# Statistics of four of the eight tiles in the last turn of a feed-forward: bn_stats on VectorE becomes two passes with row sums on ScalarE

### What is the reference?

```python
def _layernorm(x, axis=-1, eps=1e-05):
    m = jnp.mean(x, axis=axis, keepdims=True)
    v = jnp.var(x, axis=axis, keepdims=True)
    return (x - m) / jnp.sqrt(v + eps)
...
    def _L0_ffn_ref(x, w_gate, s_gate, w_up, s_up, w_down, s_down):
        g = jnp.einsum('th,ih->ti', xt, w_gate.astype(x.dtype)) * s_gate
        u = jnp.einsum('th,ih->ti', xt, w_up.astype(x.dtype)) * s_up
        h = jax.nn.silu(g) * u
        out = jnp.einsum('ti,hi->th', h, w_down.astype(x.dtype)) * s_down
        return out.reshape(orig_shape)
...
    x = _layernorm(x + _L0_ffn_ref(x, L0_ffn_w_gate, ...), axis=-1)
    return x
```

### What does the change do?

The mean and variance of tiles 0 to 3 are no longer made by DVE. ACT reads each of these tiles twice: once with Identity and a row sum (`accum_out`), once with Square, the negative mean as bias and a row sum; the elements themselves go to PSUM, into a bank of `GU` that is no longer used. POOL makes the negative mean from the first sum, between the two passes, and scale and shift from the second sum. The row sum of tile 0 stands in ACT's order ahead of the gate of the last half of the tokens, the other passes behind it, and the normalisation of a tile stands behind the first pass of the tile two further on. DVE goes from scaling and gating straight to the product of tile 4. Tiles 4 to 7 keep `bn_stats`.

```diff
+        sum_ready, mean_ready, squares_ready = (sem(f"f_{n}") for n in ("sum_ready", "mean_ready", "squares_ready"))
+        ON_SCALAR = NT // 2
+        spare = GU[0]
...
+                order(pool.memset(per_column[:, :], 1.0 / D))
+                order(pool.memset(minus_per_column[:, :], -1.0 / D))
...
+                def minus_mean(t):
+                    pool.wait_ge(sum_ready, t + 1)
+                    pool.tensor_tensor(shift[:, t:t + 1], mv[:, t, 0:1], minus_per_column[:, :], ALU.mult
+                                       ).then_inc(mean_ready, 1)
+
+                def scale_and_shift_of_squares(t):
+                    pool.wait_ge(squares_ready, t + 1)
+                    order(pool.tensor_tensor(rstd[:, t:t + 1], mv[:, t, 1:2], per_column[:, :], ALU.mult))
+                    order(pool.tensor_tensor(rstd[:, t:t + 1], rstd[:, t:t + 1], C.eps[:, 0:1], ALU.add))
+                    order(pool.tensor_tensor(rstd[:, t:t + 1], rstd[:, t:t + 1], C.half[:, 0:1], ALU.pow))
+                    pool.tensor_tensor(shift[:, t:t + 1], shift[:, t:t + 1], rstd[:, t:t + 1], ALU.mult
+                                       ).then_inc(rstd_ready, 1)
+
                 for n, t in enumerate(SCALED):
                     add_x2(t, n + 1)
-                for t in range(NT):
+                    if t == 5:
+                        minus_mean(0)
+                for t in range(ON_SCALAR):
+                    if t + 1 < ON_SCALAR:
+                        minus_mean(t + 1)
+                    scale_and_shift_of_squares(t)
+                for t in range(ON_SCALAR, NT):
                     scale_and_shift(t)
...
+                def sum_of(t):
+                    act.wait_ge(x2_added[t], 16)
+                    act.activation(spare[:, :], acc[:, t, :], ACT.Identity, accum_out=mv[:, t, 0:1]
+                                   ).then_inc(sum_ready, 1)
+
+                def squares_of(t):
+                    act.wait_ge(mean_ready, t + 1)
+                    act.wait_ge(sum_ready, t + 1)
+                    act.activation(spare[:, :], acc[:, t, :], ACT.Square, bias=shift[:, t:t + 1],
+                                   accum_out=mv[:, t, 1:2]).then_inc(squares_ready, 1)
...
+                    if pos == 2:
+                        act.wait_ge(h_ready, 4 * LAST + 2)
+                        sum_of(0)
+                for t in range(ON_SCALAR):
+                    if t:
+                        act.wait_ge(squares_ready, t)
+                    squares_of(t)
+                    if t + 1 < ON_SCALAR:
+                        act.wait_ge(squares_ready, t + 1)
+                        sum_of(t + 1)
+                    if t:
+                        normalise(t - 1)
+                for t in range(ON_SCALAR - 1, NT):
                     normalise(t)
...
-                    for t in range(4):
-                        statistics(t)
-                    for t in range(4, NT):
+                    for t in range(ON_SCALAR, NT):
                         finish_scaled(t)
                         statistics(t)
```

More of the change, by code:

```diff
@@ L1909, in feed_forward @@
         ones, minus = sb("ffn_ones", [P, 1], F32), sb("ffn_minus_one", [P, 1], F32)
+        per_column, minus_per_column = sb("ffn_per_column", [P, 1], F32), sb("ffn_minus_per_column", [P, 1], F32)
         stats, mv = sb("stats_f", [P, NT, 2, 6], F32), sb("mv_f", [P, NT, 2], F32)
@@ L1974, in _ @@
                 pool.memset(ones[:, :], 1.0).then_inc(ones_made, 1)
-                order = Chain(pool, pool_order, 1 + 3 * NT)
+                order = Chain(pool, pool_order, 3 + 3 * NT)
                 order(pool.memset(minus[:, :], -1.0))
+                order(pool.memset(per_column[:, :], 1.0 / D))
+                order(pool.memset(minus_per_column[:, :], -1.0 / D))
                 def add_x2(t, n):
@@ L1982, in scale_and_shift @@
                 def scale_and_shift(t):
-                    pool.wait_ge(stats_ready, t + 1)
+                    pool.wait_ge(stats_ready, t - ON_SCALAR + 1)
                     order(pool.tensor_tensor(shift[:, t:t + 1], mv[:, t, 0:1], minus[:, :], ALU.mult))
@@ L2229, in turn @@
                             read_total(i + 1, 0)
-                chain = Chain(dve, dve_order, NT + NT // 2)
+                chain = Chain(dve, dve_order, NT)
                 def scale(t):
```

### Where does the old version spend its time?

One profiled execution on the slowest core, in us unless ns is written; L12 is line 12 of the kernel. 1 busy time (PEld: TensorE's weight loads), 2 busy tenths in 40 slices (PEclk: granted clock), 3 DMA queues, 4 the chain that ended last, 5 costly groups with the idle time before them and its releaser, 6 DMA issues. The chain is left out here.

```text
span 1612.8 us, 26012 instructions
## 1 busy us (share of the span) xinstructions
PE 1441.0 (89%) x8930; PEld 1101.1 (68%) x8930; DVE 1018.5 (63%) x2268; ACT 667.5 (41%) x1607; POOL 371.7 (23%) x497
## 2 busy tenths in 40 slices
PE   6999999999986999578978999459999999999984
PEld 4777777777764878455545677347777877777763
DVE  4455555655565455368758766866666667666657
ACT  4555555555552122256645666441222122222212
POOL 2454463554443222023311111200000000000004
PEclk9999999999998999679887999779999999999997
DMA  4110220210034542170002121152222222121207
GB/s 183 40 54 15 67 68 2 67 67 27 2 141 139 165 124 85 34 309 2 2 1 49 31 52 53 52 183 65 68 78 63 67 78 78 58 72 52 65 8 202
DMA packets 54588, 119.63 MB, mean 74 GB/s; under 512 B 7222, under 2 KB 29768, under 8 KB 53320
## 3 DMA queue, kind: packets, MB, share of 16 engines
q1 hardware_dynamic: 52312, 106.60, 19.8%
q0 software_dynamic: 2160, 11.54, 3.6%
HBM read 86.66 MB, written 24.12 MB: 69 GB/s over the span
## 5 line engine op out<-in xcount | busy, mean ns | idle before, releaser
L2016 PE MATMUL ffn_GU<-x2h,ffn_hi 128*128 128x512 f32 x704 | 278.6, 396 | 3.7 <-issue 3.7
L2016 PE MATMUL ffn_GU<-x2l,ffn_hi 128*128 128x512 f32 x704 | 275.9, 392 | 0.0
L357 POOL TENSOR_TENSOR sa_probs<-sa_probs,sa_inverse 128x128 f32<-128x128 f32 (+3 forms) x256 | 176.6, 720 | 208.7 <-DVE sa_inverse L309 207.9
L757 PE MATMUL sa_projected<-xh,wh 128*128 128x512 f32 x384 | 160.2, 417 | 17.2 <-DVE xl L871 12.5
L2125 ACT ACTIVATE ffn_gate<-ffn_GU,ffn_scales 128x512 f32<-128x512 f32 x44 | 30.3, 689 | 347.7 <-PE ffn_GU L2016 347.7
L2016 PEld LDWEIGHTS ffn_GU<-x2h,ffn_hi 128*128 128x128 f32 x704 | 133.1, 189 | 32.2 <-issue 3.9
L240 ACT ACTIVATE sa_probs<-sa_S,sa_shift 128x128 f32<-128x128 f32 (+3 forms) x256 | 131.8, 525 | 55.1 <-DVE sa_shift L250 53.1
L2032 PE MATMUL Y<-ffn_hi,ffn_hh 128*128 128x512 f32 x352 | 144.2, 410 | 10.5 <-DVE ffn_hl L2202 3.3
L757 PE MATMUL sa_projected<-xh,wl 128*128 128x512 f32 x384 | 152.6, 397 | 0.0
L757 PE MATMUL sa_projected<-xl,wh 128*128 128x512 f32 x384 | 152.6, 397 | 0.0
L2016 PEld LDWEIGHTS ffn_GU<-x2l,ffn_hi 128*128 128x128 f32 x704 | 133.2, 189 | 27.6
(11 more groups left out here) (273 smaller groups left out, 2876.0 us busy)
## 6 DMA issues: line engine op xcount, KB each, us to landing
ffn_raw<-in_ffn SPq DMA_DIRECT2D x66, 512.0 KB, 3.8
raw_weights<-in_wqkv SPq DMA_DIRECT2D x24, 512.5 KB, 4.2
raw_weights<-in_wo SPq DMA_DIRECT2D x8, 512.0 KB, 5.6
scratch_x<-raw_weights SPq DMA_DIRECT2D x8, 512.0 KB, 3.4
x_pair<-scratch_x SPq DMA_DIRECT2D x4, 1024.0 KB
x_pair<-x_then_sums POOLq DMA_DIRECT2D x4, 1024.0 KB, 7.1
scratch_x<-x_then_sums SPq DMA_DIRECT2D x4, 1024.0 KB, 4.0
x_then_sums<-scratch_x POOLq DMA_DIRECT2D x8, 512.0 KB, 7.6
```

Source lines behind the costliest of these rows:

```text
L357: last = pool.tensor_tensor(p, p, A.inverse[:, u % RING, j:j + 1].broadcast_to((P, n)), ALU.mult)
L757: last = pe.matmul(bank[:, :], w[:, m, c, :], x[:, c, at], start=(k == 0), stop=(k == len(terms) - 1), skip_group_check=True)
L2016: last = pe.matmul(bank, w[s][m][:, c * P:(c + 1) * P], x[:, c, at], start=(n == 0), stop=(n == len(terms) - 1))
```

### How long did it take before?

| | |
|---|---|
| median of 3 runs | 1615.21 us (1609.33 to 1617.48) |
| the profiled execution: its own time, its span | 1614.84 us, 1612.8 us |
| busy over the whole span: PE, DVE, ACT, POOL | 89%, 63%, 41%, 23% |
| last product of the last gate and up group starts | 1578.55 us |
| POOL issues the addition of x2 to tile 0, to tile 4 | 1568.90, 1576.94 |
| last instruction of a compute engine (ACT, tile 7) | 1607.84 to 1609.08 us |

### Faster or slower?

The edit hardly moved the run time (-0.42%).

The kernel after took 1607.71 us (median of four runs, 1604.98 to 1611.81) against 1616.18 us of the kernel before (median of four runs, 1609.33 to 1617.48); the ratio, here that of the means of these runs, is 0.9958, 95% interval 0.9938 to 0.9979, a gain of 3 to 10 us. The profiled execution took 1611.81 us, its span is 1610.0 us.

The account below looks back on a forecast made before the run. The prediction took DVE to bound the last stretch: 5.98 us of statistics removed, DVE starting tile 4 4.1 us earlier after waiting for TensorE, so about 4 us (0.25%) less in all: 1611.5 us, range 1606 to 1617.

Parts of the forecast that it names:

- not all of the 5.98 us is gained: Last stretch: TensorE's slow products of tile 4 (0.63 us each) end about 1586.03, so DVE starts tile 4 4.1 us earlier.
- this wait is a fixed term: DVE ahead of tile 4: its start was set at about 1586.1, with TensorE's products at 0.63 us each.
- the residual of tile 4 lands in time: DMA ahead of DVE's addition for tile 4: issued at 1576.94, it should land in time, costing nothing.
- that of tile 0 too: First sum on ACT, ahead of the last gate: a residual landing 10.8 us after issue would delay the last products 2 us.
- a near tie with DVE: End of last stretch: ACT's passes end near 1598, POOL's steps for tiles 4 to 7 at 1604, DVE at 1602.3.
- ACT's passes cost as much with a row sum as without: ACT, tiles 0 to 3: passes taken at 1.24 us; 0.3 us more with a row sum would eat 2 us of gain.

### Why was the prediction right in its time, and which step of it was off?

The prediction forecast 1611.5 us, 1606 to 1617, no change of over 0.5% either way, by a gain of about 4 us (4.1 us off the 1615.21 us before would be 1611.1). The kernel after took 1607.71 us in four runs, and 1610.63 us in twelve later ones, with ratios to the kernel before of 0.9958 (0.9938 to 0.9979) and 0.9979 (0.9966 to 0.9992). That the time lies in the range says little of the mechanism: the range is 11 us wide, holds no change at all as well, and 1607.71 lies near its lower end. The mechanism is borne out by the last stretch in the traces, of which there are two of the kernel after: the first from the four runs, the second from the twelve.

The main cause of the gain is that DVE, which ends last, no longer spends 5.98 us on the statistics of tiles 0 to 3 and starts tile 4 about 4.1 us earlier. With that load alone put back on DVE, on other data and with ACT's passes left in place, the kernel took 0.9998 (0.9986 to 1.0010) of the time of the kernel before, and its last stretch was as long as before to 0.01 us (30.54 against 30.53, from the last gate and up product to the end of the last normalisation).

- *That not all of the 5.98 us is gained, as the products of tile 4 run slowly.* This held: DVE waited 1.85 us for them, and its product of tile 4 came 4.13 us earlier than before (forecast: 4.1). With TensorE kept busy by 14 products more in the idle time ahead, the granted clock stayed at 1.00 and not 0.50, the wait was 0.19 us, and the last stretch 25.02 us and not 26.50.
- *That this wait is a fixed term.* It isn't. After the same 3.32 us of TensorE's idle time the clock was already down at the first product of tile 4 in one trace (0.79 us) and fell only in the course of tile 4 in another (first product 0.50 us); the wait was 1.85 and 0.66 us, the gain 4.03 and 5.15 us. The forecast took the slower case, which the trace before showed; that the first trace of the kernel after met it to 0.1 us is in part luck. Before, nothing depended on it: DVE had its statistics to do meanwhile.
- *That the residual of tile 4 lands in time, and that of tile 0 too.* For tile 0 this held: the first sum on ACT ran at 1575.56, long ahead of the gate at 1580.25. For tile 4 it held in the first trace, where the residual landed 8.2 us after its issue at 1578.19, 2.1 us before DVE had ended its product of tile 4 (1588.52). In the second trace, where that product came earlier, the residual took 9.19 us, and DVE's addition began 0.08 us late for it. The forecast had no number for this term; why it took 1 us longer there stays open.
- *That ACT's passes for tiles 0 to 3, and behind them POOL's steps for tiles 4 to 7, end in a near tie with DVE.* The order was right, the sizes were off. The forecast let ACT end near 1598, 19.4 us after the last gate and up product, and POOL begin tile 4 there (its terms do not give this: 11 passes of 1.24 us from 1581.3 end at 1594.9, and it does not say which of POOL's steps make up the rest). POOL began tile 4 after 16.8 us (1596.56), as it does not wait for ACT's last pass. It then took 5.36 us for tiles 4 to 6 (to 1601.92), more than the 1.5 us a tile of the forecast: 1.31 us where nothing held it, 2.17 and 1.88 us where DVE's additions did. That left it idle for 1.72 us ahead of tile 7. The margin can be smaller: 0.41 us of idle time in the second trace, and with the 14 products more on TensorE POOL began tile 7 0.25 us after DVE had its statistics ready, where 0.07 us is usual, and set the end.
- *That ACT's passes cost as much with a row sum as without.* Nearly so: 1.15 us (sum) and 1.24 us (squares) with the reading of the accumulator, against 1.24 us for a normalisation.

The total moved by 0.42% in the first four runs where the last stretch accounts for 0.25%. The rest isn't in the last stretch of that trace; the twelve later runs, at 0.21%, do not confirm it, and the interval of the kernel with DVE's load put back (0.9986 at least) leaves no room for 2.8 us won elsewhere, though it does for up to 2.3 us. Most likely it is scatter of the runs, which lie 7 us apart for one kernel; no run shows that outright.

### What carries over to other kernels?

Work taken off the engine that ends last is worth at most the time until its next input is there: 5.98 us freed were worth 4.0 us in one trace and 5.2 us in another, since TensorE's products then came last, and in the second trace, by 0.08 us, the DMA with the residual. So read in the trace before when each input will be ready, and at which clock it is made; an engine or a queue that nobody waited for before sets the gain afterwards. Moving the work to an engine with idle time cost nothing here, as long as the engine between them (POOL) had a margin, 0.3 us in one trace and 1.7 us in the other. With the 14 products more on TensorE that margin was gone, and 0.15 us of the gain with it.

### What did the runs show of the hardware?

POOL's small steps, 0.19 us as a rule and 0.55 us for the power, were held while DVE added two operands that both lie in SBUF. POOL and DVE of the kernel after, each in its order of time:

```profile
1595.52 0.19 POOL L2004 TENSOR_TENSOR rstd_f<-rstd_f,eps 128x1 f32<-128x1 f32 x1
1595.79 0.55 POOL L2005 TENSOR_TENSOR rstd_f<-rstd_f,minus_half 128x1 f32<-128x1 f32 x1
...
1596.83 1.05 POOL L1991 TENSOR_TENSOR rstd_f<-mv_f,eps 128x1 f32<-128x1 f32 x1
```
```profile
1595.40 1.17 DVE L2294 TENSOR_TENSOR ffn_raw<-Y,ffn_raw 128x1024 f32<-128x1024 f32 x1
1596.61 1.23 DVE L2297 TENSOR_TENSOR x_then_sums<-x_then_sums,ffn_raw 128x1024 f32<-128x1024 f32 x1
```

The step that began at 1596.83, during the addition, ended at 1597.88, 0.04 us after the addition (1597.84), and the next step began 1.13 us after it, where 0.27 us is usual; those that ran during the product with one operand in PSUM (1595.40 to 1596.57) took their usual 0.19 and 0.55 us. With the 14 products more on TensorE, where POOL set the end, two such holds lay on the chain, steps of 1.10 us for 0.19 and 1.44 us for 0.55. The Trainium skill, SBUF — State Buffer, section "SBUF: two separate sides", says that a DVE operation with two SBUF inputs and a GpSimd operation that reads SBUF exclude each other for the whole of the one that started first; the rows above agree.

TensorE's clock fell to 0.50 (1.2 of 2.4 GHz) after 3.32 us without a product in all traces but the one with the additional products: by its first product in the kernel before, in the first trace of the kernel after and with DVE's load of four tiles put back, about 1.3 us after it in the second trace and with the load of one tile put back. The Trainium skill, TensorE: Matmul & The Clock Gate, section "What's actually happening", ties the clock to how busy TensorE has been of late; the traces agree, 1.00 with the additional products and 0.50 without them. What decides when exactly it falls was not tried.
